# Degree count of a graph layer: nine columns a tile on a near graph, and the logit weights folded beside it

**Profiler page.** How to read it: one execution, slowest core, us unless ns; L and a number is a source line. 1 busy time by engine, 2 the same in 40 slices (tenths; PEclk the granted TensorE clock), 3 DMA queues, 4 the chain that set the end, 5 groups by cost and what they waited for, 6 DMA issues and landing times. The chain is left out here.

```text
span 4157.9 us, 106957 instructions
## 1 busy us (share of the span) xinstructions
PE 3801.5 (91%) x22502; PEld 3084.9 (74%) x22503; DVE 3561.8 (86%) x10009; ACT 2232.6 (54%) x7648; POOL 2517.8 (61%) x3432
## 2 busy tenths in 40 slices
PE   6599977888888888699999999999999969999999
PEld 2399966777777777566666666666666649999999
DVE  9899968999999999799999999999999945555555
ACT  0177744555555555566666666666666623333333
POOL 8577746676767667476666666666666613333333
PEclk9799988999999999899999999999999969999999
DMA  0188866777777777444444444444444437878886
GB/s 20 49 262 262 263 188 192 240 240 233 240 234 240 238 239 240 169 157 159 168 153 157 170 155 165 161 155 166 161 154 165 143 119 280 282 281 279 279 280 234
DMA packets 436675, 828.54 MB, mean 199 GB/s; under 512 B 32131, under 2 KB 335491, under 8 KB 411396
## 3 DMA queue, kind: packets, MB, share of 16 engines
q1 hardware_dynamic: 398852, 723.88, 51.4%
q0 software_dynamic: 37632, 102.81, 8.2%
HBM read 465.85 MB, written 360.71 MB: 199 GB/s over the span
## 5 line engine op out<-in xcount | busy, mean ns | idle before, releaser
L1553 PE MATMUL tokens_n<-weights_n,y 128*128 128x512 f32 x1564 | 735.4, 593 | 0.0
L909 PE MATMUL agg_n<-got_n,hot_n 128*128 x2352 | 561.9, 389 | 171.8 <-DVE cent_n L716 146.5
L909 PEld LDWEIGHTS agg_n<-got_n,hot_n 128*128 128x128 f32 x2352 | 433.6, 191 | 261.1 <-issue 208.9
L1807 POOL TENSOR_TENSOR o_base<-o_x,b_out 128x256 f32<-128x256 f32 x392 | 276.7, 735 | 496.6 <-DVE o_out L1822 448.5
L1335 POOL TENSOR_TENSOR weights_n<-expd_n,inv_total_n 128x512 f32<-128x512 f32 x392 | 456.5, 1165 | 117.1 <-DVE inv_total_n L1430 117.1
L1798 ACT ACTIVATE o_hi<-o_turned 128x512 fp32r<-128x512 f32 x392 | 234.1, 597 | 522.6 <-PE o_turned L1786 522.6
L808 POOL TENSOR_TENSOR base_n<-base_n,b 128x256 f32<-128x256 f32 x392 | 336.3, 859 | 273.9 <-ACT base_n L845 269.9
L1828 DVE TENSOR_TENSOR o_lo<-o_turned,o_hi 128x512 fp32r<-128x512 f32 x392 | 271.5, 693 | 266.1 <-ACT o_hi L1798 266.1
L1517 PE MATMUL agg_n<-got_hi_n,hot_n 128*128 x1176 | 454.7, 416 | 30.9 <-DVE got_n L1412 30.9
L801 POOL DMA_INDIRECT got_n<-messages,src_now_n x392 | 413.3, 1054 | 103.8 <-issue 46.9
L1296 ACT ACTIVATE expd_n<-logits_n,neg_top_n 128x64 f32<-128x64 f32 x1568 | 463.6, 307 | 0.0
(11 more groups left out here) (203 smaller groups left out, 11354.4 us busy)
## 6 DMA issues: line engine op xcount, KB each, us to landing
slice_weights<-weights_n SPq DMA_DIRECT2D x98, 1024.0 KB, 4.0
o_weights<-slice_weights SPq DMA_DIRECT2D x98, 1024.0 KB, 6.0
t_rows<-in_x SPq DMA_DIRECT2D x98, 512.0 KB, 4.4
messages<-t_out SPq DMA_DIRECT2D x98, 512.0 KB, 3.2
own_n<-messages SPq DMA_DIRECT2D x98, 512.0 KB, 5.3
base_n<-in_x SPq DMA_DIRECT2D x98, 512.0 KB, 5.6
messages<-out_n SPq DMA_DIRECT2D x98, 512.0 KB, 5.3
z<-base_n SPq DMA_DIRECT2D x98, 512.0 KB
```

Of the source, the lines that this page charges most:

```text
L909: done = pe.matmul(agg[:, j, :], hot[:, b * SLOTS + j, n, :], got[:, bass.ds(k, 1), :].rearrange("p a d -> p (a d)"), start=n == 0, stop=n ...
L1553: done = pe.matmul(tokens[c][:, :], m.y[0:rows, b % 2, j, c * P:(c + 1) * P], weights[0:rows, b, j, :], start=at == 0, stop=at == last_tile)
L1807: pool.tensor_tensor(base[:, b % 2, j, :], x1[:, b, j, :], m.b_out[:, :], ALU.add).then_inc(base_ok, 1)
```

**Old kernel.**

| what | us |
|---|---|
| median of three runs (lowest, highest) | 4151.59 (4146.16, 4158.5) |
| the profiled execution, its own time | 4159.53 |
| the profiled execution, its span | 4157.9 |

**Reference program.**

```python
src = concat([edge_index[0], arange(n)]); dst = concat([edge_index[1], arange(n)])
deg = segment_sum(ones(src.shape[0]), dst, num_segments=n)
dinv = where(deg > 0, rsqrt(maximum(deg, 1e-12)), 0.0)
norm = dinv[src] * dinv[dst]

def gcn_conv(h, W, b):
    m = (h @ W)[src] * norm[:, None]
    return segment_sum(m, dst, num_segments=n) + b
...
temp = clip(temperature, 0.1, 5.0)
x_mid = (x @ W_x + b_x)                                      # 8 heads of 64
slice_weights = softmax((x_mid @ W_slice + b_slice) / temp)  # 8 heads of 64 slices
```

**Patch.** The degree count becomes two stages. `judge_edges` splits the targets, tests the edges and sets the flag; its block also loads the attention's small inputs and fills constants. Then the program branches on the flag. With the flag set, which it is for this graph, `count_near` counts: the high one-hot of all tiles is one comparison of 392x9 columns, the low one-hots come eight tiles at a time from one VectorE comparison, and each matmul adds 9 columns around the tile. Its loop is unrolled. First edges come from two small products in place of the scan. The products for the attention's weights (`Folding`) run in the middle of the count, and the stage `prepare_attention` is gone. `count_any` (the old method) serves other graphs.

```diff
-def count_degrees(nc, m):
+def judge_edges(nc, m):
...
         @block.sync
...
+            sp.dma_start(m.wx_t[:, :, :], m.wx_t_dram.rearrange("(h c) f -> c h f", c=HD)).then_inc(rows_in, 16)
+            sp.dma_start(m.w_slice[:, :], m.w_slice_dram).then_inc(rows_in, 16)
+            sp.dma_start(m.bx_t[:, :], m.bx_t_dram).then_inc(rows_in, 16)
+            sp.dma_start(m.b_slice[:, :], m.b_slice_dram).then_inc(rows_in, 16)
+            sp.dma_start(m.temp[:, :], m.temp_dram.partition_broadcast(P)).then_inc(rows_in, 16)
             sp.wait_ge(zeroed, 1)
...
+            sp.wait_ge(rows_in, 176)
...
+            dve.wait_ge(consts, 3)
+            link(dve.tensor_tensor(apart[:, :], dst, edge_id[:, :], ALU.subtract))
+            link(dve.tensor_tensor(bad[:, :], apart[:, :], apart[:, :], ALU.mult))
+            link(dve.tensor_scalar(apart[:, :], bad[:, :], float(NEAR * NEAR), None, ALU.is_gt))
+            dve.wait_ge(prev_in, 16)
+            link(dve.tensor_tensor(bad[:, :], prev_i[:, :], m.dst_i[:, :], ALU.is_gt))
+            link(dve.tensor_tensor(apart[:, :], apart[:, :], bad[:, :], ALU.max))
+
+            dve.wait_ge(split, 5)
+            link(dve.tensor_tensor(bad[:, 0:nt - 2], m.hi_f[:, 0:nt - 2], m.hi_f[:, 2:nt], ALU.is_ge))
+            link(dve.tensor_tensor(apart[:, 0:nt - 2], apart[:, 0:nt - 2], bad[:, 0:nt - 2], ALU.max))
+            link(dve.tensor_reduce(any_bad[:, :], apart[:, :], AX.X, ALU.max))
+            dve.sem_inc(judged, 1)
+            dve.wait_ge(judged, 2)
+            link(dve.tensor_scalar(m.near[:, :], n_bad[:, :], 0.0, None, ALU.is_equal))
...
+def count_degrees(nc, m):
+
+    near = nc.values_load(m.near[0:1, 0:1], min_val=0, max_val=1)
+    with nc.If(near == 1):
+        count_near(nc, m)
+    with nc.Else():
+        count_any(nc, m)
...
+    def lessen(self, dve, m, lessened):
+
+        dve.tensor_tensor(self.less[:, :, 0:D - 1], m.wx_t[:, :, 0:D - 1],
+                          m.wx_t[:, :, D - 1:D].to_broadcast([HD, HEADS, D - 1]), ALU.subtract).then_inc(lessened, 1)
+        dve.tensor_copy(self.less[:, :, D - 1], m.bx_t[:, :]).then_inc(lessened, 1)
+        dve.tensor_scalar(self.clipped[:, :], m.temp[:, :], 0.1, 5.0, ALU.max, ALU.min).then_inc(lessened, 1)
+        dve.wait_ge(lessened, 3)
+        dve.reciprocal(self.inv_temp[:, :], self.clipped[:, :]).then_inc(lessened, 1)
+
+    def fold(self, pe, m, lessened, folded_ok):
+
+        pe.wait_ge(lessened, 2)
+        for c in range(KD):
+            for h in range(HEADS):
+                done = pe.matmul(self.folded[:, c, h * SL:(h + 1) * SL], self.less[:, h, c * P:(c + 1) * P],
+                                 m.w_slice[:, :], start=True, stop=c < KD - 1)
+                if c == KD - 1:
+                    done = pe.matmul(self.folded[:, c, h * SL:(h + 1) * SL], m.last_row[:, :], m.b_slice[:, :],
+                                     start=False, stop=True)
+        done.then_inc(folded_ok, 1)
...
+def count_near(nc, m):
...
+    batch, ring = 8, 6
+    span = 2 * BEHIND + 1
+    batches = nt // batch
...
+        new_semaphore = cleared_semaphores(nc, ctx)
...
+            dve.tensor_copy(lo_b[:, :], m.lo_f[:, :]).then_inc(split, 1)
+            dve.tensor_tensor(step_b[:, :], m.hi_f[:, :], m.tile_number[:, :], ALU.subtract).then_inc(split, 1)
+            dve.wait_ge(split, 2)
+            dve.wait_ge(consts, 2)
+            dve.tensor_tensor(hot_step[:, :, :], step_b[:, :, None].to_broadcast([P, nt, span]),
+                              place_b[:, None, :].to_broadcast([P, nt, span]), ALU.is_equal).then_inc(split, 1)
+            for i in range(batches):
+                wait(dve, counted, batch * (i - ring + 1) + 1 if i >= ring else 0)
+                dve.tensor_tensor(hot_lo[:, i % ring, :, :],
+                                  lo_b[:, i * batch:(i + 1) * batch, None].to_broadcast([P, batch, P]),
+                                  column_b[:, None, :].to_broadcast([P, batch, P]), ALU.is_equal).then_inc(lo_hot, 1)
+                if i == 1:
+                    folding.lessen(dve, m, lessened)
+                if i == batches * 3 // 4:
+                    folding.finish(dve, m, lessened, folded_ok)
...
+            dve.wait_ge(counted, nt + 1)
+            dve.tensor_copy(edges[:, :], counts[:, :]).then_inc(copied, 1)
+            dve.tensor_scalar(degree[:, :], counts[:, :], 1.0, 1e-12, ALU.add, ALU.max).then_inc(degree_ok, 1)
+            dve.wait_ge(summed, 1)
+            for k in range(m.chunks):
+                last = dve.tensor_copy(tile_sum[0:rows(k), k:k + 1], of_tile[0:rows(k), k:k + 1])
+                last.then_inc(copied, 1)
+            dve.wait_ge(rooted, 1)
+            dve.reciprocal(m.dinv[:, :], root[:, :]).then_inc(degree_ok, 1)
+            dve.wait_ge(summed, 2)
...
+            pe.matmul(counts[:, :], none[:, :], step_b[:, :], start=True, stop=False).then_inc(counted, 1)
+            for e in range(nt):
+                if e % batch == 0:
+                    pe.wait_ge(lo_hot, e // batch + 1)
+                a, z = max(0, e - BEHIND), min(nt, e + BEHIND + 1)
+                pe.matmul(counts[:, a:z], hot_lo[:, e // batch % ring, e % batch, :],
+                          hot_step[:, e, a - e + BEHIND:z - e + BEHIND], start=False, stop=e == nt - 1
+                          ).then_inc(counted, 1)
+                if e == nt // 2:
+                    folding.fold(pe, m, lessened, folded_ok)
+
+            pe.wait_ge(copied, 1)
+            for k in range(m.chunks):
+                done = pe.matmul(of_tile[0:rows(k), k:k + 1], edges[:, k * P:k * P + rows(k)], ones[:, :],
+                                 start=True, stop=True)
+            done.then_inc(summed, 1)
+            pe.wait_ge(copied, 1 + m.chunks)
+            for k in range(m.chunks):
+                done = pe.matmul(first_edge[:, :], tile_sum[0:rows(k), k:k + 1], m.below[0:rows(k), k, :],
+                                 start=k == 0, stop=k == m.chunks - 1)
+            done.then_inc(summed, 1)
...
-def prepare_attention(nc, m):
...
+        judge_edges(nc, m)
         count_degrees(nc, m)
         transform(nc, m)
-        prepare_attention(nc, m)
         near = nc.values_load(m.near[0:1, 0:1], min_val=0, max_val=1)
```

More of the change, by code:

```diff
@@ L162, in count_degrees @@
         sem = lambda n: ctx.enter_context(nc.semaphore(n))
[L163 to L169, removed]
+        prev_i = sb("prev_i", [P, nt], I32)
+        lo_i, hi_i = sb("lo_i", [P, nt], I32), sb("hi_i", [P, nt], I32)
         edge_id, apart, bad, any_bad = (
             sb(n, s) for n, s in (("edge_id", [P, nt]), ("apart", [P, nt]), ("bad", [P, nt]), ("any_bad", [P, 1])))
[L172 to L180, removed]
-        dst_in, prev_in, rows_in, zeroed = sem("dst_in"), sem("prev_in"), sem("rows_in"), sem("zeroed")
[L182 to L186, removed]
+        ones, zeros = sb("j_ones", [P, 1]), sb("zeros", [P, SLOTS * D])
+        n_bad = ctx.enter_context(nc.psum_tensor("n_bad", [1, 1], F32))
+        dst_in, prev_in, rows_in, zeroed = sem("dst_in"), sem("prev_in"), sem("rows_in"), sem("zeroed")
+        consts, selected, split, linked, judged = (
+            sem(n) for n in ("consts", "selected", "split", "linked", "judged"))
         block = ctx.enter_context(nc.Block())
@@ L200, in _ @@
                              zeros[:, :]).then_inc(rows_in, 16)
-            sp.wait_ge(rows_in, 96)
+            sp.wait_ge(rows_in, 176)
+        @block.gpsimd
+        def _(pool):
+            pool.iota(edge_id[:, :], [[P, nt]], base=0, channel_multiplier=1,
+                      allow_small_or_imprecise_dtypes=True).then_inc(consts, 1)
+            pool.memset(ones[:, :], 1.0).then_inc(consts, 1)
+            pool.iota(m.tile_number[:, :], [[1, nt]], base=0, channel_multiplier=0,
+                      allow_small_or_imprecise_dtypes=True).then_inc(consts, 1)
+            pool.memset(m.dst_f[:, 0:BEHIND], -1.0).then_inc(consts, 1)
+            pool.memset(m.dst_f[:, BEHIND + nt:], -1.0).then_inc(consts, 1)
+            pool.iota(m.columns[:, :], [[1, P]], base=0, channel_multiplier=0,
+                      allow_small_or_imprecise_dtypes=True).then_inc(consts, 1)
+            pool.memset(zeros[:, :], 0.0).then_inc(zeroed, 1)
+            pool.memset(m.ident[:, :], 0.0).then_inc(consts, 1)
+            pool.memset(m.earlier[:, :], 1.0).then_inc(consts, 1)
+            pool.iota(m.spare[:, :], [[1, SLOTS]], base=m.np, channel_multiplier=SLOTS,
+                      allow_small_or_imprecise_dtypes=True).then_inc(consts, 1)
+            pool.memset(m.below[:, :, :], 1.0).then_inc(consts, 1)
+            pool.memset(m.y[:, :, :, D - 1:D], 1.0).then_inc(consts, 1)
+            pool.memset(m.half[:, :], -0.5).then_inc(consts, 1)
+            pool.memset(m.last_row[:, 0:P - 1], 0.0).then_inc(consts, 1)
+            pool.memset(m.last_row[:, P - 1:P], 1.0).then_inc(consts, 1)
+            pool.wait_ge(consts, 14)
```

(155 more changed lines are left out.)

159 lines of the change are left out of this document (33 added, 126 removed).

**Outcome.** Run time went down by 2.3%.

The changed kernel takes 4057.91 us (median of four runs, 4055.44 to 4058.55) against 4152.74 us for the kernel before, timed with it. The ratio is 0.9767 with a 95% interval of 0.9754 to 0.9779: 94.8 us less. The profiled execution took 4057.65 us, its span is 4056.0 us.

A forecast was written before the change was run, and what follows sets the result against it. The prediction took VectorE's making of one-hots to bound the count: about 110 us instead of 180 up to the transform saves 70 us, 96 us with the deleted stage, giving 4056 us, range 4036 to 4082 us.

The forecast's parts named there:

- VectorE bounds the count: Degree count: VectorE sets its length, making one-hots for 121.0 + 60.0 us of the 179.66 us with almost no idle time.
- The comparisons: New count on VectorE: one comparison of 392x9 columns and 49 of 1024 columns, 63 us together.
- The alternative that the 16-bit comparison runs at double rate: Count: with the bf16 comparison twice as fast, TensorE would bound and some 12 us more would go.
- The fold in the count: Count: folding adds 6 us on VectorE and perhaps 8 us of waiting while TensorE folds and the ring is full.
- The deleted stage: Stage of the attention's weights, between transform and first convolution: deleting it saves 26 us.
- Judging of the edges and branch: Start of the kernel, ahead of the count: judging the edges with its loads and the branch takes about 18 us.
- tail: From the degrees to the transform's first transfer: loses the scan, keeps some 14 us of 18.7 us.
- the sum: Up to the first convolution: 70 us saved before the transform, 96 us with the deleted stage.
- The way to the other side: Count: short matmuls fail to overlap weight loads, 0.6 us each, 235 us of count, kernel 4225 us; chance of slower 0.02.
- The lower clock: Count: should TensorE fall to its lower clock under such short matmuls, the count takes 20 us more.

**Why the prediction was right.**

The prediction was 4056 us with a range of 4036 to 4082; measured were 4057.91 us. Its mechanism held: VectorE's one-hots bound the count, fewer and larger comparisons shortened it, and a stage fell away. The number is closer than its terms were, and that is luck.

**Main cause.** VectorE made the one-hots of the degree count one tile at a time and paid for each instruction, and the change makes them in 50 instructions, of which one makes all the high ones. Before, that was 612 comparisons on VectorE and 172 on GpSimd. The start of the next stage, 179.7 us before and 101.7 us after, shows it. With the high one-hots alone made tile by tile again, nine columns each, it came at 144.6 us (the kernel took 4104 us): that one instruction is worth 42.9 of the 77.9 us. With the low ones alone made tile by tile it came at 109.2 us (7.4 us), with both at 152.6 us.

The 27 us from there to 179.7 add up from the two traces. The one-hots took 148 us in the kernel before (0.38 us a tile, in a loop with registers and waits, with 392 columns and GpSimd's help) and 116 us in the variant (0.30 us a tile): 32 us. The stretch from the last one-hot to the degrees, which before held the judging of the edges, got 6 us shorter, and the tail (from the degrees to the next stage's first transfer) 7 us. Against that stand 11 us by which the one-hots start later, since the judging now runs ahead of the count, and 8 us of folding and its wait. These parts were not run one by one.

**"VectorE bounds the count": right, and by instructions more than by columns.** Matmuls of nine columns alone did not shorten the kernel (ratio 1.0013). Nine columns in one-hots and matmuls together, still tile by tile, started the next stage 3 us earlier (ratio 0.9994), and with GpSimd taken out as well the kernel got slower (ratio 1.0047, next stage at 184.7 us). Outside the register loop a comparison holds VectorE for 0.134 us with nine columns, 0.163 us with 128 and 0.23 us with 392. So 392 comparisons of nine columns take 52.5 us (392 x 0.134) where one instruction of 3528 columns takes 3.8 us. Going from 392 columns to nine would by itself save about 38 us (392 x (0.23 - 0.134), an estimate) outside the register loop; inside it, with GpSimd's help, the next stage started 3 us earlier. No run has wide one-hots in the unrolled loop, so the shares of narrowing and unrolling are not shown apart. A further column costs 0.26 ns in these tile-by-tile comparisons ((0.23 - 0.163) / 264) and about 1.1 ns in the batched ones, which is why batching the low one-hots gave little: eight tiles take 1.30 us one by one (8 x 0.163) and 1.13 us as one instruction.

The Trainium skill says in "VectorE: DVE Perf Modes", section "The TRN2 errata — SBUF-src ops pay a fixed extra latency per instruction", that many small tiles pay this latency each time and a large one once. The runs agree in kind; its table would put a nine-column instruction at (58 + 9) / 0.96 = 70 ns, an estimate from that page, and the trace has 134 ns.

**The comparisons: 63 us predicted, 59.7 us measured.** 49 of 1024 columns were busy for 55.9 us and the wide one for 3.8. The alternative that the 16-bit comparison runs at double rate did not come: one instruction of 1024 columns started every 1.13 us, 1.1 ns a column. By the Trainium skill, "VectorE: DVE Perf Modes", section "What auto-detection actually checks", the double rate of a two-source instruction needs 16-bit tensors with a step of one; here the source with the low parts repeats one element 128 times (a step of zero), and the trace agrees with the single rate.

**The fold in the count: 6 + 8 us predicted, 5.8 + 8.1 us measured.** VectorE prepared for 2.6 us, waited 8.1 us, since TensorE folded from 50.8 to 64.1 us and the ring of six batches was full, and finished for 3.2 us. With a ring of 14 the wait was gone and the next stage started 8.0 us earlier.

**The deleted stage: 26 us predicted, 26.4 us measured** between the transform's start and the first convolution's. It is not what folding there is worth: with the stage put back, and its work out of the count, the first convolution started 8.8 us later, since the count got 15.9 us shorter.

**Judging of the edges and branch: 18 us predicted, 14.9 us measured; tail: 14 and 12.0 us.** The judging chain ended at 12.5 us and the first instruction of the branch started 2.4 us later. With the smaller comparisons these terms made the front 101.7 us and not 110, so the saving up to the first convolution was 104.3 us and not 96.

**What hid that miss.** Up to the first convolution 8.3 us more were saved than the sum had. The sum took every later stage as unchanged, but the second convolution lasted 1650.7 us instead of 1643.4, which gives 7.3 us back; the other later stages were 4.9 us shorter together, so 101.9 us are left between the spans. The other 7.1 us, down to 94.8 between the medians, are nearly all that the profiled execution of the kernel before was 6.8 us above its median. So errors of opposite sign met, and most of what closed the gap is the spread between executions of the kernel before.

**The way to the other side** was that a short matmul does not overlap its weight load and takes 0.6 us. In the changed kernel 43 of them went through in 1.31 us, 0.03 us each. The lower clock did not come either: the granted clock was 1.00 in every stretch of the count. (In the old loop with nine-column one-hots it did fall to 0.50.)

**What to carry to other kernels.**

When an engine makes many small tiles, price the instruction before the columns: compare the starts of neighbours, not the mean duration, and look for one instruction with broadcast operands that makes them all. Price the column in both forms too, since the large instruction can pay more for each. Narrowing tile-by-tile work in a loop with registers and waits can leave the time where it was, and so can narrowing the engine that only follows. Where work moves from a stage of its own into a busy loop, count what it takes there, the wait that a short ring turns it into included; and compare starts of stages, since the total also holds what later stages do.

**What the runs showed that was not expected.**

**The second convolution's length depends on the build.** Its code was the same in all kernels, and it lasted (from its first load to the token mixing's first, one trace of each) 1642.1 to 1645.5 us in the kernel before and its two variants that leave GpSimd in the count, 1650.2 us in the variant without, 1650.7 to 1654.2 us in the changed kernel and four of its variants, and 1681.7 us in the variant with both kinds of one-hots made tile by tile. In that one, VectorE's waits from 1675 to 3250 us begin with

```profile
DVE src_now_n L1487 <- issue: 57.7, 21, 3.0
DVE y_lo_n L1544 <- issue: 31.1, 21, 1.7
```

while the kernel before has only the first of them (57.8 us in 21 waits). There are 21 pauses of up to 1.7 us at one fixed instruction, once in each turn of the loop, and no engine or transfer that it waited for. In the changed kernel a shorter pause stands at another instruction (10.4 us in 23 waits); the variant with the attention's weights in a stage of their own has none there but 65.9 us at the instruction of the first row above, and its second convolution took 1654.2 us. The Trainium skill says in "Runtime: NRT & Kernel Launch", section "Instruction fetch mechanics", that instructions come in blocks of 16 KiB, and that a taken branch to a block that isn't held stalls until it is fetched. Pauses that keep their place in the loop and differ between builds with other code ahead of it fit that; no run here moved the code alone, so this stays a reading and not shown.

**Mean duration is not pace.** In unbroken rows, VectorE's comparisons lasted 230 ns (9 columns), 248 ns (128) and 1215 ns (1024), and started every 134, 163 and 1130 ns: each duration is some 90 ns longer than the pace. In the old loop, the two groups of one-hots summed to 181 us of busy time in a count of 152 us for the same reason.

**The granted clock fell and the matmuls were booked the same.** Two kernels ran the same nine-column matmuls in the same loop, with wide one-hots at a granted clock of 1.00 (2.4 GHz) and with narrow ones at 0.50 (1.2 GHz) from 20 to 140 us. A matmul was booked with 187 ns in the one and 186 ns in the other. TensorE waited for one-hots for 59 us of the one count and 41 us of the other, so a price of the lower clock could hide there. Why the clock fell was not tried.
